# Attention units whose scores, max subtraction and bias use all 128 rows of TensorE

## What was changed

The scores read all 128 rows of the block-diagonal keys and of the queries instead of the 32 rows that hold a bank's two heads; the other rows of these keys are zero. So the four banks' matmuls, which lay in four row groups, each take the whole array. The indicator that subtracts the maximum becomes one of 128 rows per bank, zero but for -1 at the bank's heads; it is stored where the unsplit keys were, and GpSimd fills it later, after the low key parts. The bias matmul gets 128 rows instead of 64, zeros below.

```diff
--- before.py
+++ after.py
@@ -154,17 +154,19 @@
         bo_hi = w_stage[0:P // 2, 3, 0:C // 2].bitcast(F16)
         ones_r = carve([P], F32, 1)
         ones_f = carve([P], F32)
-        bo_hl = carve([UT, C], F16, P // 2)
+        bo_hl = carve([UT, C], F16)
         k_from = used[0]
         k_f = carve([HF, BK], F32)
         k_h = carve([HF, BK], F16)
         k_l = carve([HF, BK], F16)
         head_mask = carve([HH], F16)
         k_to = used[0]
+        neg_ind = arena[:, k_from:k_from + RT * HF * 2 * KV].rearrange(
+            "p (r h a k) -> p r h a k", r=RT, h=HF, a=2)
+        assert RT * HF * 2 * KV <= 2 * HF * BK
         k_blk = carve([2, B, HF, HH, KV], F16)
         v_blk_h = carve([B, HD // 2, OW], F16)
         v_blk_l = carve([B, HD // 2, 2 * D], F16)
-        neg_ind = carve([HF, 2, KV], F16)
         m_t = carve([T], F16)
         stats = carve([2, GT, 6], F32)
         stats1 = carve([NT, 6], F32)
@@ -250,6 +252,7 @@
 
 
         const_ready = sem("const_ready")
+        neg_ready = sem("neg_ready")
         k_loaded = sem("k_loaded")
         q_loaded = sem("q_loaded")
         v_loaded = sem("v_loaded")
@@ -357,7 +360,7 @@
 
         block = ctx.enter_context(nc.Block())
 
-        N_CONST = 29
+        N_CONST = 24
         N_K, N_Q, N_V = 5, 4, 9
         CHAIN_OF = (1, 2, 3, 3, 4, 4, 4, 4)
         SCORED = (0, 4, 10, 17, 24, 32, 40, 48)
@@ -587,7 +590,6 @@
         def _(pool):
             pool.memset(ident[:, :], 0.0).then_inc(const_ready, 1)
             pool.memset(head_mask, 1.0).then_inc(const_ready, 1)
-            pool.memset(neg_ind, 0.0).then_inc(const_ready, 1)
             pool.memset(ones_r, 1.0).then_inc(const_ready, 1)
             pool.memset(m_cl, 0.0).then_inc(const_ready, 1)
             pool.memset(ones_f, 1.0).then_inc(const_ready, 1)
@@ -612,7 +614,7 @@
                       allow_small_or_imprecise_dtypes=True).then_inc(const_ready, 1)
             pool.iota(dump_row[:, :], pattern=[[0, 1]], base=T + 1, channel_multiplier=1,
                       allow_small_or_imprecise_dtypes=True).then_inc(const_ready, 1)
-            pool.wait_ge(const_ready, 19)
+            pool.wait_ge(const_ready, 18)
             pool.affine_select(out=tri[:, :], in_=tri[:, :], compare_op=ALU.is_gt, fill=0.0, base=0,
                                pattern=[[1, P]], channel_multiplier=-1).then_inc(const_ready, 1)
             pool.affine_select(out=ident[:, :], in_=ident[:, :], compare_op=ALU.not_equal, fill=1.0, base=0,
@@ -620,19 +622,25 @@
 
             pool.affine_select(out=head_mask, in_=head_mask, compare_op=ALU.is_ge, fill=0.0, base=0,
                                pattern=[[-D, HH]], channel_multiplier=1).then_inc(const_ready, 1)
-            pool.wait_ge(const_ready, 22)
+            pool.wait_ge(const_ready, 21)
             pool.affine_select(out=head_mask, in_=head_mask, compare_op=ALU.is_ge, fill=0.0, base=D - 1,
                                pattern=[[D, HH]], channel_multiplier=-1).then_inc(const_ready, 1)
 
-            for r in range(RT):
-                rows = neg_ind[r * RP:(r + 1) * RP]
-                pool.wait_ge(const_ready, N_CONST - 6 + r)
-                pool.affine_select(out=rows, in_=rows, compare_op=ALU.not_equal, fill=-1.0, base=-2 * r,
-                                   pattern=[[-HH, HF], [-1, 2], [0, KV]],
-                                   channel_multiplier=1).then_inc(const_ready, 1)
             for h2 in range(2):
                 pool.wait_ge(const_ready, N_CONST - 2 + h2)
                 pool.memset(v_blk_h[h2 * KV:(h2 + 1) * KV, :, :, 2 * D + h2:2 * D + h2 + 1], 1.0).then_inc(const_ready, 1)
+            def negative_rows():
+
+                pool.wait_ge(kl_ready, 1)
+                pool.wait_ge(kh_ready, 1)
+                pool.memset(neg_ind, 0.0).then_inc(neg_ready, 1)
+                pool.wait_ge(neg_ready, 1)
+                for r in range(RT):
+                    at = neg_ind[:, r]
+                    pool.affine_select(out=at, in_=at, compare_op=ALU.not_equal, fill=-1.0, base=-(RP + 2) * r,
+                                       pattern=[[-HH, HF], [-1, 2], [0, KV]],
+                                       channel_multiplier=1).then_inc(neg_ready, 1)
+
             def normal_low(n):
 
                 pool.wait_ge(xnh_ready, n + 1)
@@ -687,6 +695,8 @@
                                        ALU.subtract).then_inc(gate_split, 1)
                     pool.wait_ge(wo_hi, 1)
                     pool.tensor_tensor(wo_hl[:, 1], wo_f, wo_hl[:, 0], ALU.subtract).then_inc(wo_lo, 1)
+                if n == 5:
+                    negative_rows()
                 if n == 6:
                     pool.wait_ge(vh_ready, 1)
                 if n in (6, 7):
@@ -1657,20 +1667,20 @@
                 for hf in range(HF):
                     for i, (a, c) in enumerate(THREE):
                         for r in range(RT):
-                            rows = slice(r * RP, (r + 1) * RP)
                             ins = mm(bank[r][:, bass.ts(hf, UC)],
-                                     k_blk[rows, a, u // UB, hf, 2 * r:2 * r + 2, :].rearrange("p h k -> p (h k)"),
-                                     qx[rows, c, hf, bass.ts(u, UC)], hf == 0 and i == 0, False)
+                                     k_blk[:, a, u // UB, hf, 2 * r:2 * r + 2, :].rearrange("p h k -> p (h k)"),
+                                     qx[:, c, hf, bass.ts(u, UC)], hf == 0 and i == 0, False)
                             if hf == HF - 1 and i == 2:
                                 ins.then_inc(st_scored, 1)
 
             def subtract_max(u, r):
                 pe.wait_ge(mt_copied, u * UC // GC + 1)
                 pe.wait_ge(st_clipped, RT * u + r + 1)
-                rows = slice(r * RP, (r + 1) * RP)
+                if u == 0 and r == 0:
+                    pe.wait_ge(neg_ready, RT + 1)
                 for hf in range(HF):
-                    ins = mm(bank[r][:, bass.ts(hf, UC)], neg_ind[rows, hf].rearrange("p a k -> p (a k)"),
-                             m_t[rows, bass.ts(u, UC)], False, True)
+                    ins = mm(bank[r][:, bass.ts(hf, UC)], neg_ind[:, r, hf].rearrange("p a k -> p (a k)"),
+                             m_t[:, bass.ts(u, UC)], False, True)
                 ins.then_inc(st_ready, 1)
 
             def weigh(u, r):
@@ -1716,7 +1726,7 @@
                     pe.wait_ge(mt_copied, NG - 2)
                 if u >= 1:
                     pe.wait_ge(y_added, u)
-                mm(bank[6][:, :], ones_h[0:P // 2, :], bo_hl.rearrange("p t c -> p (t c)"), True, False)
+                mm(bank[6][:, :], ones_h[:, :], bo_hl.rearrange("p t c -> p (t c)"), True, False)
                 for t in range(UT):
                     for i, (a, c) in enumerate(THREE):
                         for hf in range(HF):
```

## The program it belongs to

```python
def _L0_xattn_ref(query, key_value, Wq, bq, Wk, bk, Wv, bv, Wo, bo):
    q = (query @ Wq + bq).reshape(B, Nq, H, D).transpose(0, 2, 1, 3)
    k = (key_value @ Wk + bk).reshape(B, Nkv, H, D).transpose(0, 2, 1, 3)
    v = (key_value @ Wv + bv).reshape(B, Nkv, H, D).transpose(0, 2, 1, 3)
    attn = jnp.clip(jnp.einsum('bhqd,bhkd->bhqk', q, k) * scale, -CLAMP, CLAMP)
    attn = jax.nn.softmax(attn, axis=-1)
    x = jnp.einsum('bhqk,bhkd->bqhd', attn, v).reshape(B, Nq, Cq)
    return x @ Wo + bo

x = x + xattn(_layernorm(x), ctx_768, ...)                 # x is (4, 1024, 256), ctx_768 (4, 64, 192)
x = x + shared_and_top2_experts(_layernorm(x), ...)        # SwiGLU experts, hidden width 512
```

## Where the time went without the edit

| | |
|---|---|
| time, median of 3 | 671.09 us (671.08 to 671.54) |
| span of the profiled execution | 674.0 us |
| TensorE matmul busy | 600.2 us, 89% |
| VectorE, ScalarE, GpSimd busy | 417.2, 346.7, 394.7 us |
| share of TensorE in the chain that ended last | 47% |

### Its profile

One profiled execution on the slowest core, in us unless ns is written; L12 is line 12 of the kernel. 1 busy time (PEld: TensorE's weight loads), 2 busy tenths in 40 slices (PEclk: granted clock), 3 DMA queues, 4 the chain that ended last, 5 costly groups with the idle time before them and its releaser, 6 DMA issues.

```text
span 674.0 us, 15448 instructions
## 1 busy us (share of the span) xinstructions
PE 600.2 (89%) x5212; PEld 406.8 (60%) x5212; DVE 417.2 (62%) x928; ACT 346.7 (51%) x572; POOL 394.7 (59%) x333
## 2 busy tenths in 40 slices
PE   3698679999998999998879999999999999999990
PEld 1243235565565655554545778787878787878860
DVE  5998775897676854899964444444544544444540
ACT  3988387697678874654454333333333333333330
POOL 6589589888763122431372546666757665657542
PEclk9899865797659999999999999999999999999995
DMA  8443501143226889875556545666665666655532
GB/s 269 87 77 78 143 1 34 32 111 66 33 33 167 198 178 257 279 137 122 130 134 97 112 79 98 96 107 89 105 91 104 97 102 91 109 89 96 100 36 33
DMA packets 121102, 72.44 MB, mean 107 GB/s; under 512 B 91779, under 2 KB 114246, under 8 KB 121030
## 3 DMA queue, kind: packets, MB, share of 16 engines
q1 hardware_dynamic: 101974, 44.01, 29.0%
q0 software_dynamic: 19056, 27.43, 24.5%
HBM read 29.47 MB, written 22.15 MB: 77 GB/s over the span
## 4 chain that ended last, share of the span: by engine, by line
PE 47%; DVE 13%; POOL 12%; issue 8%; SPq 7%; ACT 7%; DMA 4%; POOLq 0%; ACTq 0%; DVEq 0%
PE bank L1544 46%; POOL arena L730 5%; SPq L550 5%; DMA out<-w_stage,map_i 3%; DVE hidden L1434 2%; DVE bank L1442 2%; POOL arena L723 2%; POOL arena L639 2%; PE bank L1910 1%; ACT arena L825 1%; POOL arena L653 1%; POOL qx L646 1%; DVE arena L1406 1%; DVE bank L1130 1%; ACT arena L927 1%
## 5 line engine op out<-in xcount | busy, mean ns | idle before, releaser
L1544 PE MATMUL bank<-arena 128*128 128x34 f16 (+6 forms) x1282 | 135.4, 249 | 30.2 <-DMA arena<-in_bk 7.4
L1544 PE MATMUL bank<-qx,arena 128*128 128x256 f16 (+1 forms) x1584 | 157.8, 289 | 2.3 <-DVE arena L1095 1.0
L754 POOL DMA_INDIRECT out<-w_stage,map_i x71 | 114.2, 1609 | 72.3 <-DMA out<-w_stage,map_i 33.6
L1544 PEld LDWEIGHTS bank<-qx,arena 128*128 (+1 forms) x1584 | 126.2, 101 | 23.9 <-issue 8.1
L1544 PEld LDWEIGHTS bank<-arena 128*128 128x128 f16 (+2 forms) x1282 | 72.7, 106 | 82.4 <-issue 39.7
L1513 DVE TENSOR_TENSOR hidden<-bank,hidden 128x512 f32<-128x512 f32 x71 | 49.1, 691 | 107.8 <-ACT hidden L1027 107.8
L741 POOL DMA_INDIRECT qx<-rows_d,map_i x71 | 75.1, 1057 | 55.9 <-DVE lane_w L1505 30.6
L1027 ACT ACTIVATE hidden<-bank 128x512 f32<-128x512 f32 x71 | 42.5, 598 | 125.6 <-PE bank L1544 125.6
L1544 PE MATMUL bank<-arena,w_stage 128*128 x852 | 104.8, 273 | 1.5 <-ACT w_stage L1033 1.2
L1544 PEld LDWEIGHTS bank<-arena,w_stage 128*128 128x128 f16 x852 | 82.0, 98 | 18.7 <-issue 4.9
L1544 PE MATMUL bank<-qx,w_sh 128*128 128x512 f16 x384 | 89.2, 379 | 4.5 <-DVE hidden L1434 2.7
(11 more groups left out here) (194 smaller groups left out, 701.3 us busy)
## 6 DMA issues: line engine op xcount, KB each, us to landing
w_stage<-in_w_all SPq DMA_DIRECT2D x27, 512.0 KB, 3.9
out<-x_sb POOLq DMA_DIRECT2D x16, 512.0 KB, 6.9
x_sb<-in_x SPq DMA_DIRECT2D x8, 512.0 KB, 6.8
rows_d<-arena SPq DMA_DIRECT2D x8, 512.0 KB, 4.0
qx<-rows_d,map_i POOLq DMA_INDIRECT x71, 3.2
qx<-qx SPq DMA_TRANSPOSE x71, 4.0
out<-w_stage,map_i POOLq DMA_INDIRECT x71, 4.0
arena<-arena SPq DMA_TRANSPOSE x56, 2.5
```

The costliest lines, as they stand in the source:

```text
L754: pool.indirect_dma_start(out=out, out_offset=bass.IndirectOffsetOnAxis(ap=map_i[:, 1, i:i + 1], axis=0), in_=y_sb[:, r], in_offset=None, ...
L1544: return pe.matmul(o, a, b, start=first, stop=last, skip_group_check=not check)
```

## Expected

The prediction took TensorE's clock in the sixteen attention units to decide: six early units save about 4 us, ten come out even, the drain's end saves 1 or 2, summed as 5 us less, 666 us, range 653 to 686.

## Measured

New time over old: 1.0079, so slower.

The changed kernel took 676.19 us (median of 18 runs, 670.82 to 680.41) against 671.09 us for the kernel before in the same comparison (18 runs, 667.4 to 674.33): a ratio of 1.0079, 95% interval 1.0057 to 1.0102. It is slower by 0.8%, or about 5 us.

The account below looks back on a forecast made before the run.

Parts of the forecast that it names:

- The clock: TensorE in the sixteen attention units: full clock nearly throughout after the change, against granted 0.65, 0.94 and 0.69 before.
- that it decides: Attention units: a full-clock unit becomes about 6.9 us, between 5.9 and the present mean of 7.4, so the clock decides.
- the one way to a slower kernel that was named: Attention units: clock still falling as before, scores over 5 us, the whole some 690 us; slower had chance 0.36.
- The price of the scores: Each unit's 24 score matmuls on TensorE's path: 2.6 us in turn instead of 0.83, so 1.8 us more.
- What comes back: Each unit's subtraction on TensorE: no changes between row groups, about 0.2 us at each of four pairs, 0.8 us back.
- The six early units: First six of the sixteen attention units: together they save about 4 us.
- units that GpSimd sets: Attention units bound by GpSimd's operations: they stay near 8 us.
- The ten later units: The other ten of the sixteen attention units: they come out even.
- The sum: Whole kernel: early units, later units and end of the drain together give 5 us less, 666 us.
- the end of the drain: End of the drain, counted apart from the early and later units: it saves 1 or 2 us.
- The indicator that is filled later: GpSimd's gating constants: their filling moves to where GpSimd has slack; no size given.

## Looking back

### Why the prediction was wrong

The main cause: the 24 score matmuls of a unit, which shared the array four at a time and took 0.83 us, now follow each other and take 2.78 us. They stand on TensorE's path in every unit, and the steady unit grows from 5.90 to 7.24 us. Undoing this alone, with the rest of the change kept, brought the kernel from 1.0079 to 0.9926 of the time before; doing this alone brought it to 1.0172. With eight of the 24 matmuls left out the steady unit of the changed kernel fell by 0.87 us, the whole time of the eight. The clock that the change won back was worth less than the longer scores.

- **The clock, right; that it decides, wrong.** It was forecast that TensorE would hold its full clock once it streamed full rows. The granted clock of the three stretches of the units (82 to 132, 132 to 155 and 155 to 192 us) rose from 0.65, 0.94 and 0.69 to 0.93, 1.00 and 1.00. But the one way to a slower kernel that was named was a clock that still fell, with some 690 us; the kernel got slower with the clock up.
- **The price of the scores, right in the raw time.** 1.8 us more per unit was forecast, and 2.62 us from the first score to the next group, against 0.76 to 0.90, is that. The Trainium skill, "TensorE: Matmul & The Clock Gate", section "Measured speedup vs the span model", gives 3.07 times for four row tiles with 512 columns. This trace, with 256 columns, shows 2.78 / 0.83 = 3.3.
- **What comes back, mis-sized.** 0.8 us per unit was to return because TensorE no longer changes between row groups; it was read from weight loads that sat idle for 0.2 us at each of four pairs. The runs show 0.2 us for the wider subtraction and bias: with tiled scores they took the unit from 5.90 to 5.70 us, of which VectorE was busy for 5.60, and with full-row scores from 7.43 to 7.24. Counted against the raw price of the scores, 2.62 - 0.90 = 1.72 us, the unit's growth of 1.34 leaves 0.4 us that came back in all. The Trainium skill, "TensorEngine Tiling (Array Packing)", section "Key Properties", says that a change of the tiling mode drains the engine. The gaps agree with that, and after the change they are gone from the weight loads of this stretch. But little could be won there, because VectorE sets its length. In the steady unit whose scores start at 147.19 us, VectorE's four clips and the residual addition behind them run from 149.68 to 152.77 us, and the bias can't start before:

```profile
149.68 2.49 DVE L1140 TENSOR_SCALAR bank<-bank 128x512 f32<-128x512 f32 x4 [1.45 <-PE bank L1554]
152.09 0.68 DVE L1180 TENSOR_TENSOR x_sb<-x_sb,bank 128x512 f32<-128x512 f32 x1
152.91 0.38 PE L1554 MATMUL bank<-arena,ones_h 128*128 128x512 f16 x1 [0.21 <-DVE x_sb L1180]
```

  So the unit was to be 6.9 us and is 7.24.
- **The six early units, wrong in sign.** They were to save about 4 us, and units that GpSimd sets were to stay near 8 us. No row stood behind the 4 us: from the first unit's scores to the seventh's the profile that was read has 43.3 us, and six units of the forecast 6.9 us are 41.4, which saves 1.9 at most. The changed kernel took 125.11 - 79.08 = 46.0 us for them, against those 43.3 and 43.7 in another profile of the kernel before. After the change GpSimd isn't the limit in the first of them, as its own rows show (the number in brackets is its idle time and what ended it):

```profile
86.75 4.50 POOL L740 TENSOR_TENSOR arena<-hidden,arena 128x512 f16<-128x512 f32 x4 [2.84 <-ACT arena L919]
...
95.10 4.50 POOL L740 TENSOR_TENSOR arena<-hidden,arena 128x512 f16<-128x512 f32 x4 [1.86 <-ACT arena L919]
```

  Before the change the first of these two waits was 1.93 us, and the second was none:

```profile
86.66 4.49 POOL L730 TENSOR_TENSOR arena<-hidden,arena 128x512 f16<-128x512 f32 x4 [1.93 <-ACT arena L909]
...
93.24 4.50 POOL L730 TENSOR_TENSOR arena<-hidden,arena 128x512 f16<-128x512 f32 x4
```

  GpSimd waits for ScalarE's casts, which wait for exponentials, which wait for clip, subtraction and scores: a chain in which the longer scores count. The two waits grew by 0.9 and 1.9 us, about what the six units lost. And the clock still fell there, behind waits of TensorE:

```profile
85.98 1.18 PE L1554 MATMUL bank<-arena,qx 128*128 128x512 f16 x2 [0.54 <-DVE arena L1105]
...
87.39 3.68 PE L1554 MATMUL bank<-qx,arena 128*128 128x256 f16 x24
...
102.71 0.50 PE L1601 MATMUL bank<-ident,arena 128*128 128x128 f16 x4 [2.05 <-POOL arena L711]
103.00 4.39 PE L1554 MATMUL bank<-qx,arena 128*128 128x256 f16 x24
```

  Scores that take 2.78 us at full clock took 3.68 and 4.39 there.
- **The ten later units, to come out even: by luck.** Against the profile that was read they did: from the seventh unit's scores to the sixteenth's 66.7 us, before 66.6. But another execution of the kernel before needed only 63.4 us for the same nine steps, and against it they lost 3.2. The mean spacing of 7.4 us, from which the gain was reckoned, came from one execution with a span of 674.0 us, and that kernel's other profile had 670.2. In that other profile the units were (185.17 - 78.07) / 15 = 7.1 us apart, and (191.77 - 79.08) / 15 = 7.5 after the change.
- **The sum.** Between that other profile of the kernel before and the one after the change, the first unit starts 1.0 us later, the six early units lose 2.4 and the nine steps behind them 3.2; the drain up to the transposes of the second normalisation wins 0.9 and all that follows 1.2. That is 4.5 us of span (674.7 against 670.2), close to the 5 us of the timed runs. Of the 1 or 2 us that the end of the drain was to save, the stretch from the last unit's scores to those transposes shows 0.9 against this profile, and against the one that was read a loss of 0.3.
- **The indicator that is filled later** costs nothing that shows: the first unit starts at 79.08 us after the change, and at 79.91 and 78.07 in two profiles of the kernel before.

Still open: what each level of the clock is worth by itself. No run had the tiled scores at full clock through all units; the one nearest to it, with subtraction and bias on 128 rows, won 0.7%.

### What to carry to other kernels

A higher clock and a fuller array are no gain in themselves when the added rows are zeros: weigh the longer stream at full clock against the present mix of clocks, unit by unit, and look at the steady unit first. Row tiling that runs four small matmuls at once is worth keeping where they are on TensorE's path, and what can be widened without a longer stream, such as this subtraction, may win clock almost for free. Gaps on TensorE are worth counting as a gain only where no other engine sets the length of the stretch, as VectorE did here. And when a forecast hangs on how often the clock falls, one profiled execution is a sample: compare it with the timed median, and with a second profile, before its mean is used as the price.

### What the runs showed of the hardware

In the run with the tiled scores put back into the changed kernel, one VectorE operation with two inputs in SBUF took 8.66 us, while GpSimd worked nearly without a pause. The timelines of VectorE and of GpSimd:

```profile
104.92 8.66 DVE L1200 TENSOR_TENSOR w_sh<-w_stage,w_sh 128x1024 f16<-128x1024 f32 x1
113.50 1.88 DVE L1140 TENSOR_SCALAR bank<-bank 128x512 f32<-128x512 f32 x3
```

```profile
104.82 2.12 POOL L718 TENSOR_TENSOR w_sh<-w_stage,w_sh 128x1024 f16<-128x1024 f32 x1
106.91 3.36 POOL L740 TENSOR_TENSOR arena<-hidden,arena 128x512 f16<-128x512 f32 x3
110.24 1.14 POOL L733 TENSOR_TENSOR arena<-arena 128x512 f16<-128x512 f32 x1
111.35 1.14 POOL L740 TENSOR_TENSOR arena<-hidden,arena 128x512 f16<-128x512 f32 x1
```

In the changed kernel the same operation started 0.6 us after GpSimd's long one had ended:

```profile
110.92 1.22 DVE L1200 TENSOR_TENSOR w_sh<-w_stage,w_sh 128x1024 f16<-128x1024 f32 x1
```

It took 1.22 us there. In the run that was held up it ended about 1.1 us after GpSimd's row of operations did, and GpSimd's own operations were no longer than elsewhere; the next clip, and with it TensorE, waited 7.8 us. The Trainium skill, "GPSIMD Engine Reference", section "Specifications", says that GpSimd shares its SBUF interfaces with VectorE, and that VectorE's instructions with two SBUF inputs contend; these rows agree with that, but no run took GpSimd's work away to show it. GpSimd's work beside it isn't enough for such a delay either: in the run with eight score matmuls fewer GpSimd worked on without a pause too, and the same operation, started at 105.10 us, took 1.67 us, while GpSimd's three operations beside it took 4.38 us instead of 3.37. Why VectorE was held up in the one run and GpSimd in the other stays open.

The half clock was also seen while TensorE looked 93% busy, in the stretch of the kernel before with a mean granted clock of 0.69, with 32-row matmuls and matmuls of 34 columns; with full rows the same stretch, 92% busy, had 1.00.
